# Re-stacking queries and keys in two halves, with the low half of the rotated rows made on GpSimd

### What is the reference?

```python
for l in range(4):
    h = layernorm(x, ln1_w[l], ln1_b[l])                 # x: 32 x 128 x 256
    q, k, v = ((h @ w[l]).reshape(b, t, 16, 16) for w in (wq, wk, wv))
    scores = einsum('bthd,bshd->bhts', q, k) / 16        # causal softmax follows
    x = x + softmax(scores) @ v @ w_proj[l] + b_proj[l]
    x = x + relu(layernorm(x) @ w1[l] + b1[l]) @ w2[l] + b2[l]
# rotary attention on layernorm(h), 16 heads of 16
Q, K = rope(x @ qw), rope(x @ kw)
h = h + softmax(mask(Q @ K.T / 16)) @ V @ ow
h = h + experts(layernorm(h))
```

### What was edited?

The re-stacking loop of SyncE now goes over `which` (q, k) and over j (the first and the last eight heads). For each of the four pieces it waits for that piece alone, writes it to `stack_d`, waits for the write and issues its reads: four for a piece of q, eight for a piece of k, each half as large as before. There are so twice as many transfers with the same bytes. `st_q` and `st_k` become two semaphores each; TensorE waits for the ones of j = 0 before unit 0 and for those of j = 1 before unit 2. In rotary steps the subtraction that makes the low half moves from VectorE, which did it at the start of the next slot, to GpSimd, which does it in the same slot after `pr_lo`.

```diff
--- before.py
+++ after.py
@@ -227,7 +227,7 @@
     a_ready, a_hi, a_free = sem("a_ready"), sem("a_hi"), sem("a_free")
     r_sum, r_hi, r_lo = sem("r_sum"), sem("r_hi"), sem("r_lo")
     st_out = sem("st_out")
-    st_q, st_k = sem("st_q"), sem("st_k")
+    st_q, st_k = [sem(f"st_q{j}") for j in range(KD)], [sem(f"st_k{j}") for j in range(KD)]
     shifted = sem("shifted")
     s_ready, mx, st_ready, p_exp, p_lo, pv = sem("s_ready"), sem("mx"), sem("st_ready"), sem("p_exp"), sem("p_lo"), sem("pv")
     o_rec, o_free, o_ctx = sem("o_rec"), sem("o_free"), sem("o_ctx")
@@ -381,32 +381,32 @@
                 if A is None:
                     continue
 
-                if A == "t":
-                    sp.wait_ge(a_free, ua(n, False) + 4 + 2 * which)
+                for j in range(KD):
+                    if A == "t":
+                        sp.wait_ge(a_free, ua(n, False) + 3 + 2 * which + j)
+                        sp.nop(nofuse=True)
+                    else:
+                        sp.wait_ge(r_lo, (n - TOWER) * 4 + 1 + 2 * which + j)
+                        sp.nop(nofuse=True)
+
+                    wait(sp, (st_q, st_k)[which][j], n * (STACK_Q, STACK_K)[which])
                     sp.nop(nofuse=True)
-                else:
-                    sp.wait_ge(r_lo, (n - TOWER) * 4 + 2 + 2 * which)
+                    sp.dma_start(stack_d[par, which, j], qk_hl[:, which, j]).then_inc(st_out, 16)
+                    sp.wait_ge(st_out, n * 64 + 16 * (2 * which + j + 1))
                     sp.nop(nofuse=True)
 
-                wait(sp, st_q, n * STACK_Q)
-                sp.nop(nofuse=True)
-                wait(sp, st_k, n * STACK_K)
-                sp.nop(nofuse=True)
-                sp.dma_start(stack_d[par, which].rearrange("j p h n -> p j h n"), qk_hl[:, which]).then_inc(st_out, 16)
-                sp.wait_ge(st_out, n * 32 + 16 * (which + 1))
-                sp.nop(nofuse=True)
-
-                wait(sp, st_ready, (n - 1) * UNITS)
-                sp.nop(nofuse=True)
-                for c in range(4):
-                    if which == 0:
-                        rows = stack_d[par, 0, :, :, c // 2, :].rearrange("j (i p) n -> p (j i) n", p=32)
-                        sp.dma_start(qs[32 * c:32 * c + 32, par, :, :], rows).then_inc(st_q, 16)
-                    else:
-                        for e in range(2):
-                            r = 32 * c + HD * e
-                            rows = stack_d[par, 1, :, :, c % 2, :].rearrange("j (i e p) n -> e p (j i) n", e=2, p=HD)[e]
-                            sp.dma_start(ks[r:r + HD, par, :, e, :], rows).then_inc(st_k, 16)
+                    wait(sp, st_ready, (n - 1) * UNITS)
+                    sp.nop(nofuse=True)
+                    pairs = slice(PAIRS // KD * j, PAIRS // KD * (j + 1))
+                    for c in range(4):
+                        if which == 0:
+                            rows = stack_d[par, 0, j, :, c // 2, :].rearrange("(i p) n -> p i n", p=32)
+                            sp.dma_start(qs[32 * c:32 * c + 32, par, pairs, :], rows).then_inc(st_q[j], 16)
+                        else:
+                            for e in range(2):
+                                r = 32 * c + HD * e
+                                rows = stack_d[par, 1, j, :, c % 2, :].rearrange("(i e p) n -> e p i n", e=2, p=HD)[e]
+                                sp.dma_start(ks[r:r + HD, par, pairs, e, :], rows).then_inc(st_k[j], 16)
                 if which == 0 and C == "e":
 
                     sp.wait_ge(c_xn, (n - 2) * GB + GB)
@@ -534,6 +534,11 @@
                     flat = pr[:, s % 4].rearrange("p h t -> p (h t)")
                     nc.gpsimd.tensor_tensor(pr_lo[:, s % 4].rearrange("p h t -> p (h t)"), flat, hi_view(flat),
                                             ALU.subtract).then_inc(p_lo, 1)
+                for k, kind, j in a_uses(A, s):
+                    if kind in ("qs", "ks"):
+                        w = int(kind == "ks")
+                        pool.wait_ge(r_hi, (n - TOWER) * 4 + 2 * w + j + 1)
+                        nc.gpsimd.tensor_tensor(qk_hl[:, w, j, 1, :], rot, qk_hl[:, w, j, 0, :], ALU.subtract).then_inc(r_lo, 1)
                 if s == LAST_CONTEXTS and C:
                     add_contexts(c, 7)
                 if s == LN_A_SLOT + 1 and gn is not None:
@@ -645,7 +650,7 @@
                         nc.scalar.activation(a_xt[:, j, 0, :], ps_a[:, :], ACT.Copy).then_inc(a_hi, 1)
                     elif A == "t":
                         w = int(kind == "k")
-                        wait(act, st_out, n * 32)
+                        wait(act, st_out, n * 64)
                         if kind == "q" and j == 0:
                             act.wait_ge(s_bias_a, la * 2 + 2)
                         nc.scalar.activation(qk_hl[:, w, j, 0, :], ps_a[:, :], ACT.Identity,
@@ -664,7 +669,7 @@
                         w = int(kind == "ks")
                         r = (n - TOWER) * 4 + 2 * w + j
                         act.wait_ge(r_sum, r + 1)
-                        act.wait_ge(st_out, n * 32)
+                        act.wait_ge(st_out, n * 64)
                         nc.scalar.activation(qk_hl[:, w, j, 0, :], rot, ACT.Copy).then_inc(r_hi, 1)
                 for k, kind, j in c_uses(C, s):
                     if kind in ("pj", "f2"):
@@ -740,9 +745,9 @@
 
                 bb, quad = u // 4, u % 4
                 dst = ps_s[u % 2]
-                if u == 0:
-                    pe.wait_ge(st_q, i * STACK_Q + STACK_Q)
-                    pe.wait_ge(st_k, i * STACK_K + STACK_K)
+                if u in (0, 2):
+                    pe.wait_ge(st_q[u // 2], i * STACK_Q + STACK_Q)
+                    pe.wait_ge(st_k[u // 2], i * STACK_K + STACK_K)
                 wait(pe, mx, i * UNITS + u - 1)
                 mm(dst[:], ident16[:], mask_ts[:, :].unsqueeze(1).broadcast_to([P, 4, T]), start=True, stop=False)
                 for z in range(2):
@@ -1095,16 +1100,7 @@
                 V.tensor_tensor(o_hl[:].rearrange("p h a d -> p h (a d)"), o_ps[:, :, 0:2 * HD],
                                 rec[:, :].unsqueeze(2).broadcast_to([P, 8, 2 * HD]), ALU.mult).then_inc(o_free, 1)
 
-            def rotary_lo(kind, j):
-                w = int(kind == "ks")
-                r = (n - TOWER) * 4 + 2 * w + j
-                dve.wait_ge(r_hi, r + 1)
-                V.tensor_tensor(qk_hl[:, w, j, 1, :], rot, qk_hl[:, w, j, 0, :], ALU.subtract).then_inc(r_lo, 1)
-
             for s in range(SLOTS):
-                for k, kind, j in a_uses(A, s - 1) if s else ():
-                    if kind in ("qs", "ks"):
-                        rotary_lo(kind, j)
                 for k, kind, j in v_uses(B, s):
                     dve.wait_ge(a_hi, ha(b, B == "r") + (k + 1 if B == "t" else k - 7))
                     src = ps_a[:, :].rearrange("p (h d) -> p h d", d=HD)
```

### Where does the old version spend its time?

How to read it: one execution, slowest core, us unless ns; L and a number is a source line. 1 busy time by engine, 2 the same in 40 slices (tenths; PEclk the granted TensorE clock), 3 DMA queues, 4 the chain that set the end, 5 groups by cost and what they waited for, 6 DMA issues and landing times.

```text
span 2625.3 us, 66440 instructions
## 1 busy us (share of the span) xinstructions
PE 2267.7 (86%) x22224; PEld 1663.7 (63%) x22224; DVE 1884.9 (72%) x3691; ACT 1669.8 (64%) x4110; POOL 1281.3 (49%) x1533
## 2 busy tenths in 40 slices
PE   2799999999899999898899989999888676778996
PEld 1576667766676676676667666777666444555764
DVE  3777777777777777877777777777778766664653
ACT  0576767656676766666676757667666556676652
POOL 5355545444454544454554445545444444684443
PEclk8899999999999999999999999999999888888998
DMA  6332332224223332422223433222222244343431
GB/s 156 65 86 57 75 64 53 50 54 98 51 50 68 70 60 49 103 50 50 50 58 62 73 66 62 51 50 50 49 49 50 65 95 94 54 99 129 153 124 43
DMA packets 174595, 186.30 MB, mean 71 GB/s; under 512 B 38160, under 2 KB 146576, under 8 KB 174224
## 3 DMA queue, kind: packets, MB, share of 16 engines
q1 hardware_dynamic: 167056, 164.77, 30.2%
q0 software_dynamic: 7168, 16.92, 2.2%
HBM read 129.20 MB, written 52.43 MB: 69 GB/s over the span
## 4 chain that ended last, share of the span: by engine, by line
PE 55%; DVE 16%; issue 11%; DMA 6%; ACT 5%; POOL 5%; SPq 1%; DVEq 1%; POOLq 0%; ACTq 0%
PE ps_c L884 14%; PE ps_c L893 12%; PE ps_a L809 4%; PE ps_a L790 4%; PE ps_st L762 3%; DMA out_dram<-ks,e_idx 3%; PE ps_st L761 3%; PE ps_s L747 3%; PE ps_s L750 3%; DVE negm L1087 2%; PE ps_c L831 2%; DVE c_x L1009 2%; ACT shift L632 2%; DVE x L1210 1%; PE ps_c L820 1%
## 5 line engine op out<-in xcount | busy, mean ns | idle before, releaser
L535 POOL TENSOR_TENSOR pr_lo<-pr 128x512 f16<-128x512 f32 x640 | 695.7, 1087 | 1059.7 <-ACT pr L661 1032.3
L632 ACT ACTIVATE shift<-mask_ts,negm 128x128 bf16<-128x128 bf16 x2560 | 812.1, 391 | 180.2 <-DVE negm L1087 180.1
L1087 DVE TENSOR_REDUCE negm<-ps_s 128x4 f32<-128x512 f32 x640 | 437.5, 684 | 209.7 <-PE ps_s L750 209.3
L661 ACT ACTIVATE pr<-ps_st 128x512 f32<-128x512 f32 x640 | 372.0, 581 | 138.2 <-PE ps_st L762 138.1
L884 PE MATMUL ps_c<-c_xt,w1s 128*128 128x512 f16 x1728 | 402.2, 383 | 28.2 <-DVE c_xt L1175 24.4
L761 PE MATMUL ps_st<-ident,shift 128*128 128x128 bf16 x2560 | 370.0, 225 | 29.0 <-ACT shift L632 29.0
L762 PE MATMUL ps_st<-qs,ks 128*128 128x128 f16 x2560 | 370.5, 225 | 6.2 <-issue 6.1
L893 PE MATMUL ps_c<-w2s,hid 128*128 128x256 f16 x3072 | 356.1, 272 | 0.2
L893 PEld LDWEIGHTS ps_c<-w2s,hid 128*128 128x128 f16 x3072 | 290.6, 98 | 33.9
L761 PEld LDWEIGHTS ps_st<-ident,shift 128*128 128x128 bf16 x2560 | 257.4, 101 | 73.0 <-ACT shift L632 33.6
L747 PE MATMUL ps_s<-mask_ts,ident 128*128 128x512 bf16 x640 | 254.6, 398 | 44.4 <-DMA ks<-stack_d 37.5
(11 more groups left out here) (133 smaller groups left out, 3649.3 us busy)
## 6 DMA issues: line engine op xcount, KB each, us to landing
stack_d<-qk_hl SPq DMA_DIRECT2D x80, 512.0 KB
qs<-stack_d SPq DMA_DIRECT2D x160, 256.0 KB, 5.0
ks<-stack_d SPq DMA_DIRECT2D x320, 128.0 KB
raw_f<-in_L_tok_w_dram SPq DMA_DIRECT2D x8, 1024.0 KB, 6.1
raw_f<-in_L_ffn_W_dram SPq DMA_DIRECT2D x8, 1024.0 KB, 5.5
pr<-in_L_ffn_W_dram SPq DMA_DIRECT2D x7, 1024.0 KB
out_dram<-x SPq DMA_DIRECT2D x8, 512.0 KB, 5.9
tokens_d<-c_x SPq DMA_DIRECT2D x4, 512.0 KB, 5.2
```

Source lines behind the costliest of these rows:

```text
L535: nc.gpsimd.tensor_tensor(pr_lo[:, s % 4].rearrange("p h t -> p (h t)"), flat, hi_view(flat), ALU.subtract).then_inc(p_lo, 1)
L632: last = nc.scalar.activation(shift[:, u % 2, h, :], mask_ts[:, :], ACT.Identity, bias=negm[:, u % 4, h:h + 1])
L661: nc.scalar.activation(pr[:, s % 4], ps_st[s % 2][:], ACT.Exp, scale=SCORE).then_inc(p_exp, 1)
L1087: V.tensor_reduce(negm[:, u % 4, :], ps_s[u % 2][:], AX_X, ALU.max, negate=True).then_inc(mx, 1)
```

### How long did it take before?

| | before |
|---|---|
| time, median of 3 | 2623.27 us (2620.54 to 2633.33) |
| profiled execution, own time | 2627.18 us |
| its span | 2625.3 us |
| TensorE (PE) busy | 2267.7 us, 86% |
| VectorE (DVE) busy | 1884.9 us, 72% |
| ScalarE (ACT) busy | 1669.8 us, 64% |
| GpSimd (POOL) busy | 1281.3 us, 49% |
| chain that ended last | PE 55%, DVE 16%, issue 11%, DMA 6%, ACT 5%, POOL 5% |
| window 1800 to 1870 us (tower), of 70 us | PE 66.74, DVE 55.20, ACT 50.75, POOL 35.39; clock 1.00 |
| window 2050 to 2110 us (rotary), of 60 us | PE 41.02, DVE 43.03, ACT 36.84, POOL 25.29; clock 0.89 |
| window 2170 to 2230 us (rotary), of 60 us | PE 42.69, DVE 42.64, ACT 38.37, POOL 26.73; clock 0.86 |
| POOL making `pr_lo`, 128x512 | 1087 ns each, 640 times |

### Did it help?

The edit saved 1.1% of the run time.

The changed kernel took 2594.74 us (median of 4 runs, 2590.98 to 2599.39) against 2622.6 us before (now the median of 4 runs, 2620.54 to 2633.33). The medians differ by 27.9 us. The ratio of the two kernels, estimated from all their runs and so not exactly the quotient of the medians, is 0.9886, with a 95% interval of 0.9854 to 0.9919: 1.1% faster. The profiled execution took 2599.39 us, with a span of 2597.6 us against 2625.3 us.

A forecast was written before the change was run, and what follows sets the result against it. Rotary steps were held by the last slot stopping until all keys landed; in the tower TensorE was nearly always busy. Terms 8 + 8 + 3 + 6 + 2 - 4 = 23 us gave about 2600 us, range 2584 to 2618 us.

The forecast's parts named there:

- middle four rotary steps, early start: Four rotary steps with output transfers: unit 0 needs only the first eight heads; about 2 us a step, 8 us in all.
- last two rotary steps: The last two rotary steps, without the output transfers, were to give 4 us each, 8 us.
- first step: The very first step, with 20.1 us of waiting for re-stacked keys, was to give perhaps 3 us.
- VectorE's relief: VectorE loses 32 subtractions, 22 us; of TensorE's 41.5 us waiting for its rotary bank perhaps 6 us come back.
- tower: Tower steps may give back 4 us through four write-and-read rounds on one queue.
- clock: Less idling should keep the clock, 0.86 in the rotary steps, a little higher: 2 us.
- unit 2 then waits some 2 us: In four rotary steps the second key half lands near 2238, the first near 2230, so unit 2 waits some 2 us.
- The other side: Second key half late for unit 2 in all 40 steps, 20 us, about 2643 us; slower by over 0.5%: 0.06.

### Why was the prediction right, and where its terms were off?

**The main cause.** The kernel became 27.9 us faster because the first attention unit of a group in the rotary steps no longer waits for all keys, but for its own half. A unit is the scores of four heads of one sequence; unit 0 is the first of a group, and unit 2 the first that needs the second half. TensorE used to idle before unit 0 in the four middle rotary steps, 17.4 us in all, and its waits for the keys there are down to 1.2 us. These four steps fell from 218.84 to 196.19 us, which is 22.7 of the 27.7 us between the two traces. Three runs show it. With the halves alone, and the low half still made on VectorE, the kernel took 2597.04 us. With GpSimd making the low half and the keys moved whole it took 2623.33 us against 2622.2 us before. With the transfers in halves, but unit 0 waiting for both halves, it took 2614.3 us, and the four steps 212.95 us, with 15.1 us of waiting for the keys before unit 0. So it takes both: the halves, and a wait for each where it is first used.

**The forecast** was 2600 us and the time 2594.74 us. The mechanism was the one named, and its place, the middle rotary steps, was among those named. That the sum came so near was in part luck: one term is 14.7 us too small and one 5.6 us, two others are 6 us too large each, and two stretches that had no term added 3.5 and took 1.7 us. The terms were these:

| term, us | forecast | measured in the trace |
|---|---|---|
| middle four rotary steps, early start | 8 | 22.7 |
| last two rotary steps | 8 | 1.8 |
| first step | 3 | 8.6 |
| VectorE's relief | 6 | none measurable (2623.33 against 2622.2 us with it alone) |
| tower | -4 | -7.2 |
| clock | 2 | within the rows above; TensorE's busy time in the middle four fell by 11.0 |
| first two rotary steps | no term | 3.5 |
| drain and experts | no term | -1.7 |

**The middle four steps were mis-sized.** The step that failed was "unit 2 then waits some 2 us". The forecast had the second key half landed some 8 us after the first, 14 us after the first read of all, and so took back half of the 4 us that unit 0 gains. In the changed kernel the first key half's reads go out at 2200.13, the second half's at 2206.14, and unit 2 starts at 2211.62 without idling, so all had landed 11.5 us after the first read at the latest. Before unit 2 TensorE idled for 0.67 us in one of the four steps and for 1.25 us in another, 1.9 us where the forecast took back about 8; before unit 0 it did not idle at all. In the kernel before, the eight whole reads were issued in 3.65 us, and unit 0 started 6.9 us after the last (2235.25 - 2228.39); with the second half read alone behind the first, and waited for, unit 0 started 2.0 us after the last was issued (2222.93 - 2220.96). So the transfers in halves end soon after they are issued, and SyncE's issuing (twice 3.6 us for the keys) takes a good part of their time. The Trainium skill, *DMA: Bandwidth & Descriptors*, "Rules for kernel authors", says to coalesce small transfers, since under 64 KB one pays mostly overhead. The key reads went the other way, from 128 KB to 64 KB each, just to that bound; with the issue hidden behind compute the trace shows no loss by it in these steps. The same table says to issue a DMA early, compute, and wait for its semaphore late; the trace agrees: with the halves waited for together before unit 0 TensorE idled for 15.1 us in these steps, with the second wait put off to unit 2 for 1.9 us.

The 22.7 us are also more than the waits for the keys alone, which fell by some 16 us. Counted by TensorE's time, 11.7 us are less idling (67.83 to 56.18 us; some of the removed wait came back as waits for other engines, that for ScalarE's `shift` growing from 13.5 to 16.3 us) and 11.0 us are less busy time for the same work. Behind each wait the matmuls ran at the lower of the two clock levels: a 128x512 matmul of the scores took 0.61 us right behind the wait and 0.38 us in the changed kernel. The granted clock of the four steps rose from 0.86 to 0.93, and TensorE's busy time fell from 151.01 to 140.01 us. How much of the gain is the clock's isn't settled: with GpSimd's part alone the clock there was 0.90 and TensorE's busy time 143.62 us, and the steps still took 218.65 us.

**The last two steps gave 1.8 us, not 8.** The forecast took 4 us before unit 0 in each for time that would come back; the trace had 3.5 and 3.4 us. TensorE's waits in the last two rotary steps, before and then after (us in total, times, longest):

```profile
PE ps_s L747 <- issue: 6.9, 2, 3.5
...
PE ps_o L776 <- POOL pr_lo L535: 3.1, 3, 1.8
...
PE ps_a L790 <- DVE vs L1112: 0.8, 2, 0.5
```

```profile
PE ps_o L781 <- POOL pr_lo L535: 8.7, 8, 1.8
...
PE ps_a L795 <- DVE vs L1108: 4.8, 2, 3.5
```

"Issue" means that the profile shows nothing that TensorE waited for; but this idling stands before unit 0, and in the four kernels with the halves at most 0.2 us of it are left. So the 6.9 us went, and the waits for GpSimd's `pr_lo` and for VectorE's copy into `vs` grew by 9.6 us. In these steps GpSimd also issues 32 gathers and was busy for 75.67 of 101.63 us before and for 81.05 of 99.84 us after. The halves alone, without the new subtraction on GpSimd, did hardly better (99.27 us). What held these steps were the gathers: with the 32 moved elsewhere the two steps took 86.65 us, 6.3 us less by less idling and 6.9 us less by shorter busy time, at a clock of 0.96 in place of 0.86. The forecast had read GpSimd's room from another step, 26.73 of 60 us.

**VectorE's relief was worth nothing measurable.** The forecast took 6 us from the 22 us of subtractions that VectorE loses, since TensorE waited 41.5 us for VectorE to empty its rotary bank. After the change this wait was still 38.7 us, and 40.5 us with the subtraction moved and nothing else. What empties the bank are the products with the cosine and sine tables, and they are about as long as before (692 and 685 ns). VectorE itself had stood idle before them until TensorE had filled the bank, for 23.7 us in 17 cases; the subtraction was not what held them up. On GpSimd it takes 1157 ns in place of 683 ns, 1.7 times as long. The Trainium skill, *GPSIMD Engine Reference*, "Elementwise — side-by-side cycle accounting", gives GpSimd 1.96 times VectorE's time for a float32 tensor-tensor add; the measured ratio here, for a 16-bit output, is lower.

**The start and the tower.** The first step ended 8.6 us earlier: its one wait for the keys fell from 20.1 to 10.5 us, where 3 us were forecast. By the end of the tower only 1.5 us of that were left (1884.33 against 1882.86 us), and the kernel with GpSimd's part alone was there at 1880.19 us. The three kernels in which unit 0 starts on the first half took 1820 to 1822 us for this stretch, the three others 1812 to 1815 us. The kernel with the halves and one common wait is among the short ones, 1814.89 us, which speaks against the halves as such. The last step of the tower is equal, 55.9 us in all six, and after the first group TensorE has no wait for the keys in the tower; 1.5 us of the changed kernel's loss are its idling before unit 2 of the first group, which falls just behind the cut. Single steps around the loading of a layer's weights differ by up to 5 us between kernels that have the same code there. Which part of the rest is such scatter, and which belongs to the early start, stays open.

**The other side.** The way in which the time would have ended higher, a second half late for unit 2 in all 40 steps, did not come about: apart from the first group TensorE idled before unit 2 for 1.9 us in the whole run.

### What carries over to other kernels?

Where a transfer through DRAM is waited for as a whole, look which part its first consumer reads, and give each part its own semaphore: the split transfer brought 0.2% with one common wait, and 1.1% with two. Before a removed wait is counted as gain, look in that same stretch for an engine that used the wait to catch up; its busy share there (GpSimd's 75.67 of 101.63 us) says more than that of a neighbouring stretch. And moving work off a busy engine pays only if the wait that is to shrink was caused by that piece of work.

### What did the runs show of the hardware?

The DMA queue of SyncE moved the same bytes in less packet time. The page of the kernel before:

```profile
q1 hardware_dynamic: 167056, 164.77, 30.2%
```

After the change it was 21.2% of the 16 engines' span for 164.80 MB in more packets, and the tower stretch shows it alone: a DMA share of 0.21 in place of 0.32 at the same 62 GB/s. It goes with the halves and not with the early start: the share was 0.21 too where unit 0 waited for both halves, and 0.31 with the keys moved whole and only GpSimd's part in. Why the packets take less time was not tested; smaller reads with a write between them are one candidate.

The granted clock in the four middle steps was 0.86 with a wait of 3.8 to 5.0 us at the end of each, and 0.93 without; right behind such a wait a 128x512 matmul took 0.61 us and the next one 0.63 us, which is the lower level, against 0.38 us. The clock follows more than these waits: with the keys moved whole and GpSimd's part in it was 0.90, behind waits of 3.8 to 6.4 us.
